# Rows of W2 formed by matmul from bf16 pieces, another W2 order, and chains moved between output tiles

### Which function is being tuned?

```
x = x + LN(attn(LN(x)));  x = x + LN(ffn(LN(x)))          # x: 2 x 8192 x 1024, float32
attn(x): v = x @ value_W.T
         stacked = [v] + [roll(v, -s, axis=1) for s in (-32,-16,-4,-1,1,4,16,32)]
         gates = sigmoid(x @ gate_W.T)                      # nine gates of 1024
         return LN(sum(stacked * gates)) * gamma + beta
ffn(x):  lt = x[:, 1:17]; even, odd = lt[:, ::2], lt[:, 1::2]
         m1 = (even[:, :4, :, None] * odd[:, :4, None, :]).reshape(B, 4096, 1024)
         m2 = (even[:, 4:, :, None] * odd[:, 4:, None, :]).reshape(B, 1024, 4096)
         h = gelu(x @ W1.T + scale * x @ m1.T + b1)
         return h @ W2.T + scale * h @ m2.T + b2
```

### What does the change do?

- W2's four rows are no longer broadcast by DMA. Each is split in three bf16 pieces (ScalarE rounds, GpSimd subtracts), stored to DRAM, and loaded back as 12 rows; a matmul with a matrix of ones and zeros sums the pieces and spreads the row over 128 partitions in `Op`, which the conversion reads. `w2t` is laid out block by block.
- W2 block 0 is loaded at group 40 into `hs`, which lies in `h`; two more buffers stage W2, and the order of buffers differs. Output tile 0 starts after block 24 of 32, and its second half after all. W1's last loads stand ahead of other loads.
- Chains 6 to 8 stand in another order beside output tiles 0 to 2.
- The first two weight groups run in two parts, the first before token tile 3 is there; evictions and normalizations of the first token tiles are reordered, and the weight loads of the start are issued later.
- The transpose of an accumulator by DMA is done in two halves.

```diff
 V_CUT = [(0, 512), (512, 896), (896, 1168)]
 G_CUT = [(0, 448), (448, 832), (832, 1040)]
 SB = 16512
+L1_AT = [(0, 0), (0, 2), (0, 4), (1, 0), (1, 2), (1, 4)]
 def _ap(t, off, dims):
...
-W2_SEQ = [0, 1, 9, 10, 11, 4, 2, 3, 7, 8, 5, 6, 0, 1, 9, 10, 7, 8, 5, 6, 0, 1, 9, 10, 5, 6, 0, 1, 5, 6, 0, 1]
+W2_SEQ = [12, 0, 1, 9, 10, 11, 4, 2, 3, 13, 7, 8, 5, 6, 0, 1, 9, 10, 11, 7, 8, 5, 6, 0, 1, 9, 10, 5, 6, 14, 1, 5]
 W2_SLOT = [3, 5, 7, 9, 1]
+W2_FREE = {3: 1, 16: 8, 20: 9, 28: 10}
 def w2_prev(i):
...
     an_d = nc.dram_tensor("an_d", [T_OWN, D], F32, kind="Internal")
     x1_d = nc.dram_tensor("x1_d", [T_OWN, D], F32, kind="Internal")
-    y2ls_d = nc.dram_tensor("y2ls_d", [32, D], F32, kind="Internal")
+    y2ls_d = nc.dram_tensor("y2ls_d", [16, D], F32, kind="Internal")
+    rs_d = nc.dram_tensor("rs_d", [12, D], BF16, kind="Internal")
     with contextlib.ExitStack() as outer:
         E = outer.enter_context
...
                 return 4 if j % 2 == 0 else 2
             return RING[(2 * (j - 5) + 1) % 3]
-        W2BUF = [S[1], S[2], HX[0], HX[1], HX[2], an[0], an[1]] + wq
+        W2BUF = [S[1], S[2], HX[0], HX[1], HX[2], an[0], an[1]] + wq + [hs, HX[3], S[4]]
         def w2_count(i):
...
                 e.dma_start(x1_d.ap()[i * 128:(i + 1) * 128, :], S[cx_of(i + 1)][:, :]).then_inc(s_x1[i % 2], 16)
             def load_e(n):
-                b = 1 if n in (1, 3, 5) else 0
-                if 2 <= n <= 5:
+                if n == 0:
+                    e.wait_ge(s_yst, 16)
+                    e.wait_ge(s_rt, 1)
+                elif n >= 2:
                     e.wait_ge(s_w1u, 8 * (n - 1))
-                elif n == 6:
-                    e.wait_ge(s_w2u, 8)
-                elif n == 7:
-                    e.wait_ge(s_x1[0], 48)
-                    e.wait_ge(s_y2, 6)
-                row = 2 * n if n < 4 else 16 + 2 * n
-                e.dma_start((S[4] if n == 7 else HX[3] if b else S[0])[:, :],
-                            _ap(y2ls_d, row * D, [[0, 128], [1, D]])).then_inc(s_e[2 if n == 7 else b], 16)
+                e.dma_start((HX[3] if n % 2 else S[0])[:, :],
+                            _ap(y2ls_d, 2 * n * D, [[0, 128], [1, D]])).then_inc(s_e[n % 2], 16)
+            def store_piece(n):
+                e.wait_ge(s_ry, n + 1)
+                e.dma_start(_ap(rs_d, 4 * n * D, [[D, 4], [1, D]]),
+                            _ap(rp[n % 2], 8 * D, [[2 * D, 4], [1, D]])).then_inc(s_rs[n], 16)
+            def load_pieces():
+                for n in range(3):
+                    e.wait_ge(s_rs[n], 16)
+                e.wait_ge(s_w1u, 24)
+                e.dma_start(Sb[0][0:12, :], rs_d.ap()[:, :]).then_inc(s_rl, 16)
             def load_w1(i):
                 if i >= 3:
...
                 e.dma_start(HX[i % 3][:, :], w1_d.ap()[i, :, :]).then_inc(s_w1s[i % 3], 16)
             def load_w2(i):
-                if i == 0:
+                if i == 1:
                     e.wait_ge(s_yt[1], yt(3))
-                elif i == 1:
+                elif i == 2:
                     e.wait_ge(s_x1[0], 32)
                     e.wait_ge(s_y2, 4)
-                elif i < 5:
-                    e.wait_ge(s_gmm, (172, 174, 177)[i - 2])
-                elif i < 8:
-                    e.wait_ge(s_w1u, (30, 31, 32)[i - 5])
-                elif i < 10:
-                    e.wait_ge(s_gmm, (179, 180)[i - 8])
-                elif i < 12:
-                    e.wait_ge(s_st[0], 128)
-                    e.wait_ge(s_st[1], 128)
-                else:
+                elif 3 <= i < 6:
+                    e.wait_ge(s_gmm, (172, 174, 177)[i - 3])
+                elif 6 <= i < 10:
+                    e.wait_ge(s_w1u, (30, 31, 32, 32)[i - 6])
+                elif 10 <= i < 12:
+                    e.wait_ge(s_gmm, (179, 180)[i - 10])
+                elif 12 <= i < 14:
+                    e.wait_ge(s_st[i - 12], 128)
+                elif i == 29:
+                    e.wait_ge(s_x1[0], 48)
+                    e.wait_ge(s_y2, 6)
+                elif i >= 14:
                     e.wait_ge(s_w2u, w2_prev(i) + 1)
                 b = W2_SEQ[i]
                 e.dma_start(W2BUF[b][:, :], w2_d.ap()[i, :, :]).then_inc(s_w2s[b], 16)
             def load_xr(i):
                 if i == 0:
-                    e.wait_ge(s_w2u, 32)
+                    e.wait_ge(s_w2u, 31)
                 else:
                     e.wait_ge(s_out, 16 * i)
                 e.wait_ge(s_x1[i % 2], 16 * (i // 2 + 1))
...
                     load_cx(3)
                 if g == 134:
                     store_x1(2)
+                if g == 40:
+                    load_w2(0)
                 if g == 137:
-                    load_w2(0)
                     load_w2(1)
+                    load_w2(2)
                 if g == 150:
                     store_x1(3)
+                    load_pieces()
                 if g == 153:
-                    load_w2(2)
+                    load_w1(29)
+                    load_w1(30)
                     load_ca(4)
                     load_cx(4)
-                    load_w1(29)
-                    load_w1(30)
+                    load_w2(3)
                 if g == 155:
-                    load_w2(3)
                     load_w1(31)
+                    load_w2(4)
                 if g == 157:
-                    load_w2(4)
-            for i in range(5, 8):
+                    load_w2(5)
+            for i in range(6, 13):
                 load_w2(i)
-            load_e(5)
-            load_w2(8)
-            load_w2(9)
             store_an(15)
-            for i in range(10, 15):
+            for i in range(13, 21):
                 load_w2(i)
-            load_e(6)
-            load_w2(15)
-            load_w2(16)
             store_x1(4)
-            for i in range(17, 21):
-                load_w2(i)
-            load_e(7)
             for i in range(21, 32):
                 load_w2(i)
             load_ca(5)
             load_xr(0)
-            e.wait_ge(s_w2u, 32)
+            e.wait_ge(s_rb, 4)
             e.dma_start(S[0][:, :], _ap(b2_d, 0, [[0, 128], [1, D]])).then_inc(s_b2, 16)
+            load_ca(6)
             load_cx(5)
-            load_ca(6)
             store_x1(5)
+            load_ca(7)
             load_cx(6)
             store_out(0)
             load_xr(1)
-            load_ca(7)
             store_x1(6)
             load_cx(7)
+            load_ca(8)
             store_out(1)
             load_xr(2)
-            load_ca(8)
             store_x1(7)
             load_cx(8)
+            load_ca(9)
             store_out(2)
             load_xr(3)
-            load_ca(9)
             for b in (1, 2):
                 i = 4 * b + 4
                 store_out(4 * b - 1)
...
             e.wait_ge(s_const, 2)
             e.tensor_copy(id_b[:, :], id_f[:, :]).then_inc(s_const, 1)
             load_w(1)
-            for i in range(4):
-                l1(i)
-                load_w(2 * i + 2)
-                load_w(2 * i + 3)
+            l1(0)
+            load_w(2)
+            l1(1)
+            load_w(3)
+            l1(2)
+            load_w(4)
+            load_w(5)
+            l1(3)
+            for g in range(6, 10):
+                load_w(g)
             for i in range(4, 10):
                 l1(i)
             for p in range(NG):
                 if p + 10 < NG:
                     load_w(p + 10)
+                if p == 20:
+                    e.memset(ind_f[:, :], 0.0).then_inc(s_ind, 1)
+                    for n in range(3):
+                        e.wait_ge(s_ind, n + 1)
+                        e.affine_select(out=ind_f[:, :], in_=ind_f[:, :], compare_op=AluOpType.not_equal,
+                                        fill=1.0, base=-4 * n, pattern=[[-1, 4]],
+                                        channel_multiplier=1).then_inc(s_ind, 1)
+                    e.wait_ge(s_ind, 4)
+                    e.tensor_copy(ind_b[:, :], ind_f[:, :]).then_inc(s_ind, 1)
+                if p == 97:
+                    e.wait_ge(s_ry, 1)
+                    e.tensor_tensor(rt[0:16, :], S[0][0:16, :], rp[0][0:16, :], SUB).then_inc(s_rt, 1)
+                if p == 99:
+                    e.wait_ge(s_ry, 2)
+                    e.tensor_tensor(rt[0:16, :], rt[0:16, :], rp[1][0:16, :], SUB).then_inc(s_rt, 1)
                 if p == 5:
                     e.wait_ge(s_te, F["l1", 9] + 1)
                     for c0, c1 in ((0, 1024), (32, 1136)):
...
                 r3(i + 1)
             chain(4)
-            chain(5)
+            r1(6)
+            r2(6)
+            r1(7)
+            r2(7)
+            r3(6)
             ro(0)
-            chain(6)
+            r1(8)
+            r2(8)
+            r3(7)
             ro(1)
-            chain(7)
+            r3(8)
             ro(2)
             for b in (1, 2):
                 ro(4 * b - 1)
...
                     t = e.transpose(T[f % 2][:, ko * 16:(ko + 1) * 16],
```

(195 more changed lines are left out.)

### Where does the old version spend its time?

The page is one execution under the profiler, slowest core; times in us unless marked ns, Lnnn a source line. Parts: engine busy times, 40 slices in busy tenths (PEclk is TensorE's granted clock), DMA queues, the critical chain, the costliest instruction groups (busy, mean ns, idle before and its releaser), DMA issues.

```text
span 1085.6 us, 15538 instructions; the slowest of 8 cores (1072.3 to 1085.6 us)
## 1 busy us (share of the span) xinstructions
PE 1034.9 (95%) x5423; PEld 533.3 (49%) x5472; DVE 639.4 (59%) x693; ACT 375.2 (35%) x464; POOL 257.2 (24%) x433
## 2 busy tenths in 40 slices
PE   3999999999999999999999899998999999999996
PEld 1566666666664444444444344343444444444442
DVE  2756566656655988888879896675543454320032
ACT  3635344444443443333333334003420243023200
POOL 4431223122211532243414030222221132110011
PEclk9999999999999999999999999998999999999998
DMA  9499786976779599997996679565342234210012
GB/s 209 113 187 156 120 123 99 147 112 101 111 106 193 111 156 187 228 153 201 211 224 162 217 230 306 172 174 165 98 136 98 84 105 118 74 67 20 1 59 77
DMA packets 107067, 152.28 MB, mean 140 GB/s; under 512 B 47920, under 2 KB 64304, under 8 KB 106992
## 3 DMA queue, kind: packets, MB, share of 16 engines
q1 hardware_dynamic: 41968, 98.86, 29.1%
q0 software_dynamic: 23040, 41.95, 26.2%
q10 hardware_dynamic: 41984, 10.49, 7.0%
HBM read 157.43 MB, written 25.30 MB: 168 GB/s over the span
## 4 chain that ended last, share of the span: by engine, by line
PE 74%; DMA 9%; DVE 8%; issue 3%; POOL 2%; ACT 2%; ACTq 1%; SPq 0%; DVEq 0%; POOLq 0%
PE G L720 40%; PE Hp L760 15%; PE Op L774 15%; DMA y2T<-Sb 3%; DMA an<-w 3%; PE G L702 2%; DMA HX<-w 2%; DVE w2t L940 1%; DMA xs<-xin 1%; DVE gb L857 1%; ACTq L1092 1%; DVE bnb L801 1%; DVE bnb L802 1%; DVE acc L866 1%; DVE S L903 1%
## 5 line engine op out<-in xcount | busy, mean ns | idle before, releaser
L720 PE MATMUL G<-y1B,wb 128*128 128x512 bf16 (+1 forms) x1319 | 278.2, 370 | 4.3 <-ACT gb L1190 2.9
L720 PE MATMUL G<-y1A,wb 128*128 128x347 bf16 (+1 forms) x1680 | 254.3, 313 | 2.6 <-ACT gb L1187 2.4
L760 PE MATMUL Hp<-y2T,w1t 128*128 128x512 bf16 x1000 | 225.3, 385 | 5.8 <-DMA y2T<-Sb 4.5
L774 PE MATMUL Op<-w2t,h 128*128 128x512 bf16 x1024 | 223.7, 381 | 4.3 <-DVE w2t L940 2.3
L720 PEld LDWEIGHTS G<-y1A,wb 128*128 128x128 bf16 x1680 | 163.2, 97 | 93.5 <-issue 4.1
L720 PEld LDWEIGHTS G<-y1B,wb 128*128 128x128 bf16 x1344 | 131.0, 98 | 148.5 <-issue 3.9
L857 DVE TENSOR_TENSOR gb<-gb,v 128x2048 f32<-128x2048 f32 x60 | 137.4, 2290 | 97.4 <-ACT gb L1187 76.9
L760 PEld LDWEIGHTS Hp<-y2T,w1t 128*128 128x128 bf16 x1024 | 101.5, 99 | 128.8 <-issue 11.5
L774 PEld LDWEIGHTS Op<-w2t,h 128*128 128x128 bf16 x1024 | 100.5, 98 | 126.8 <-issue 7.4
L866 DVE TENSOR_TENSOR acc<-acc,gb 128x1024 f32<-128x1024 f32 (+1 forms) x120 | 148.0, 1233 | 16.6 <-DVE gb L857 5.5
L552 POOL DMA_DIRECT2D wb<-wg x160 | 87.5, 548 | 285.4 <-PE G L720 272.0
(11 more groups left out here) (84 smaller groups left out, 612.9 us busy)
## 6 DMA issues: line engine op xcount, KB each, us to landing
wb<-wg POOLq DMA_DIRECT2D x160, 256.0 KB, 7.2
HX<-w SPq DMA_DIRECT2D x35, 512.0 KB, 7.7
xs<-xin SPq DMA_DIRECT2D x17, 512.0 KB, 6.3
an_d<-an SPq DMA_DIRECT2D x16, 512.0 KB, 5.5
S<-xo SPq DMA_DIRECT2D x16, 512.0 KB, 4.1
S<-an_d SPq DMA_DIRECT2D x16, 512.0 KB, 4.5
x_d<-S SPq DMA_DIRECT2D x16, 512.0 KB, 2.9
S<-x_d SPq DMA_DIRECT2D x16, 512.0 KB, 3.5
```

What stands on the lines that cost most here:

```text
L720: t = e.matmul(G[g % 2][:, b * 512:b * 512 + n], wb[g % NW][:, ko * 128:(ko + 1) * 128], src[:, ko * w + c:ko * w + c + n], start=(ko == 0 ...
L760: t = e.matmul(Hp[m % 3][:, :], w1t[:, ko * H + mg * 128:ko * H + (mg + 1) * 128], y2T[b % 2][:, ko * 512:(ko + 1) * 512], start=(ko == 0) ...
L774: t = e.matmul(Op[i % 2][:, oh * 512:(oh + 1) * 512], h[:, ko * 512 + sub * 128:ko * 512 + (sub + 1) * 128], _ap(w2t, oh * 16384 + ko * 25 ...
```

### How fast was the old version?

| | us |
|---|---|
| median of 3 runs | 1086.61 (1084.7 to 1088.83) |
| profiled execution | 1087.35 |
| span of its slowest core (core 4) | 1085.6 |
| spans of the eight cores | 1072.3 to 1085.6 |
| TensorE busy | 1034.9 (95%) |
| VectorE busy | 639.4 (59%) |
| ScalarE busy | 375.2 (35%) |
| GpSimd busy | 257.2 (24%) |

### Faster or slower?

Faster: a run takes 1.1% less time than it did.

The changed kernel takes 1071.81 us (median of 7 runs, 1070.21 to 1079.27), against 1086.61 us for the kernel before in the same sessions. The ratio is 0.989, with a 95% interval of 0.9851 to 0.9928. That is about 12 us by the ratio, and 14.8 us by the two medians. The profiled execution, of 1071.76 us, has spans of 1057.8 to 1070.2 us.

The account below looks back on a forecast made before the run. TensorE was taken as the bound, busy 1034.9 of 1085.6 us, so only pauses and lost clock could be won. 3.5 + 4.6 + 4 - 4 gave about 8 us, 1086.6 to 1078 or a little less; predicted 1077, range 1066 to 1084.

Parts of the forecast that it names:

- the end of the first layer: Last accumulation of layer 1: W1 load now first wins 3.8 plus 1.7 for the clock, less 0.9: 4.6 us.
- The start, taken as 3.5 us: Kernel start: three quarters of the first two weight groups fill later gaps of TensorE's 19.0 us waits; 3.5 us won.
- a 3.8 us wait for the last accumulation: End of first layer: TensorE's wait after VectorE waits 3.58 us for a queued W1 block; counted as won.
- the 0.9 us I allowed: End of first layer: cost of eight small row matmuls of 512 columns, subtracted from the gain there.
- W2, taken as 4 us: W2 conversion, limited by DMA: without four row broadcasts, TensorE's 2.3 us wait for the last block goes, with clock loss.
- the output tiles, taken as 4 us lost: Output tiles of block 0: a new pause with fallen clock replaces two old waits of 2.0 and 4.5 us; 4 us lost.
- The pause that I forecast: Tile 2 in block 0: first residual addition 32 us after W2, wanted 22 us after; TensorE pauses about 10 us.
- a balance of zero: W2 and output tiles of block 0 in the sum: 4 us won and 4 us lost.
- The clock, taken as 3.4 us lost behind the last wait: After the 4.5 us transpose wait in block 0's output tiles: clock at 0.66 for 10 us, 3.4 us lost.

### Why was the prediction right, and which of its steps were wrong?

The forecast was 1077 us in a range of 1066 to 1084, and the kernel took 1071.8 us (1086.6 before). The direction and the main mechanism, W2 freed from DMA, were right. That the number came out within 6 us is partly luck, as its wrong terms offset each other: by the medians of the cores the end of the first layer was 5.9 us too high, W2 and the output tiles together were 8.7 us too low, and 3.2 us more were not forecast at all.

**The main cause.** W2's rows no longer pass as four broadcasts of 0.5 MB through DMA while W2 itself loads. Waits for loads within the conversion fell from about 11 to 2.4 us, the conversion from 60.1 to 49.9 us, and TensorE's output tiles of block 0 from 66.4 to 59.3 us (medians of the cores). With W2 alone put back the kernel took 1084.96 us, ratio 0.9993 to the kernel before. That counts a loss too: with the old W2 the new order of chains costs 5.9 us. With the order of chains put back as well, the new W2 is worth 11.4 us (1079.08 us without it, 1067.67 us with it). With only the bytes of those broadcasts put back as useless traffic the conversion took 59.6 us again and the output tiles 69.4 us (the ratio, 0.9961, has an interval of 0.9902 to 1.0019 and does not settle it). Loading one W2 block early brought nothing (50.0 us and 0.9903 without it). That the bytes have the main part is shown; their exact share is not, since that run also had a wait of 2.7 to 4.3 us in the queue that the broadcasts' own kernel did not have. In the 10 us windows from 620 to 670 us whose DMA share is 0.97 or more, a core moves 322 GB/s (median over all cores, before and after; 252 to 396). The Trainium skill, in "DMA: Bandwidth & Descriptors", section "Bandwidth", says that with both cores of a memory domain streaming each gets roughly half of its bandwidth, about 358 GB/s; the trace is mostly below that, but two of 35 windows, with 390 and 396 GB/s, are above it, and no run here changed the number of cores.

**The start, taken as 3.5 us: right.** Three quarters of the first two groups ran in the gaps, and full-width groups began at 62.6 in place of 65.8 us. Whether all of it reaches the end is not shown: with the old start put back alone the kernel took 1074.85 us, but its ratio of 0.9902 can't be told from the changed kernel's 0.989, and its output tiles of block 0 took 57.0 in place of 59.3 us. With the old W2 and the old order of chains the start's gain was kept, as no later stage grew by more than 0.3 us.

**The end of the first layer, taken as 4.6 us won: wrong, and by the median of the cores in its sign.** I read a 3.8 us wait for the last accumulation off the slowest core and made it the kernel's. On the other cores it was 1.4 to 2.5 us. It fell to 0.3 or 0.4 us on all but one, while the eight row matmuls added about 2.2 us (1.03, 0.60 and 0.60 us in the timeline), not the 0.9 us I allowed. The stage grew from 57.7 to 59.0 us (median). In the slowest core of each run, which sets the kernel's time, it did shrink, from 63.0 to 60.3 us. The wait of 3.58 us for a late W1 block, on which this step rested, is gone: after 600 us VectorE waited for W1 in four cores before (up to 3.6 us) and in none after. With W2 and these loads put back alone, three cores waited 3.7 to 5.4 us there and needed 63.6 to 65.0 us for the stage. So in this stage the change helped the cores that were late, and cost the others 1.3 us. It did not end the earlier waits for W1: in three cores VectorE waited 23 to 26 us for W1 blocks over the whole kernel (1.5 to 19.7 us before), in the slowest core twice within the last groups (timeline of VectorE):

```profile
558.94 1.28 DVE L1015 SCALAR_TENSOR_TENSOR w1t<-S,oddT,HX 128x1024 bf16<-128x1024 f32 x1 [5.66 <-DMA HX<-w]
594.32 1.28 DVE L1015 SCALAR_TENSOR_TENSOR w1t<-HX,oddT,HX 128x1024 bf16<-128x1024 f32 x1 [2.87 <-DMA HX<-w]
```

At 563.5 us, soon after the first of these, TensorE began a wait of 2.88 us for an eviction. These are the cores that end last (1067.8 to 1070.2 us, four of the others 1057.8 to 1062.4 us), so the metric has a part that this change does not touch.

**W2, taken as 4 us, and the output tiles, taken as 4 us lost: mis-sized, both the same way.** The mechanism was right. The first residual addition does stand behind a chain whose input is loaded late, and it came 32.4 us after the last W2 pass (end of the pass at 669.4, tile 2 released at 701.9 us), where I had said about 32. But I had TensorE want it 22 us after that pass; as two tiles take 27.79 us, that put W2's end some 6 us after the first tile begins. It ended 2 us before (671.43 us against 669.4 us), so TensorE waited 2.7 us and not about 10 (0.7 to 5.8 us over the cores). The timeline of TensorE in the slowest core:

```profile
671.43 27.79 PE L860 MATMUL Op<-w2t,h 128*128 128x512 bf16 x128
701.89 27.79 PE L860 MATMUL Op<-w2t,h 128*128 128x512 bf16 x128 [2.67 <-DVE S L1055]
729.73 55.20 PE L832 MATMUL Hp<-y2T,w1t 128*128 128x512 bf16 x250
```

The pause that I forecast exists where W2 is slow: with the old W2 and the new order it is 12.98 us, and that kernel loses 5.9 us to the one with both old (1084.96 against 1079.08 us). With the new W2 and the old order the kernel took 1067.67 us: the reordering of chains is no part of the gain. The two steps together should have been 7.1 us won in this stage and 1.6 after it (medians), where I had a balance of zero.

**The clock, taken as 3.4 us lost behind the last wait: too much.** I took 10 us at a mean clock of 0.66 as 3.4 us. From there to the end the kernel before needed 333.3 us (median) where the changed one needs 331.7: 1.6 us, and 2.6 us in the slowest core, where the first 250 matmuls took 57.80 us in place of the 55.20 us shown above:

```profile
742.48 57.80 PE L760 MATMUL Hp<-y2T,w1t 128*128 128x512 bf16 x250 [4.54 <-DMA y2T<-Sb]
```

The window's mean also covered 2.5 us in which TensorE did nothing. A stretch of 256 matmuls of 512 columns without a pause takes 55.42 us, 216.5 ns each. The Trainium skill, in "TensorE: Matmul & The Clock Gate", section "Wait — 56ns, not 53.3ns?", gives 215.7 ns from start to start at the full clock, so the trace agrees: such stretches ran at the full clock, and the change had only the pauses and their clock to win.

**Not forecast: 3.2 us in the full-width groups.** Before, every core but none after waited 2.0 to 3.2 us in the first half of them for an eviction by ScalarE (the groups took at least 542.2 us on any core before). The kernel with only the new start and the halved transposes has this gain (539.7 us), and so has the changed kernel with the old start put back (540.5 us); neither has those waits on any core. So neither the start, nor W2, nor the order of chains is needed for it, and the halved transposes are what is left. That is shown by elimination only; no run had the halves alone.

### What carries over to other kernels?

Where a staging loop is limited by DMA, count every byte in its window: a row broadcast to 128 partitions moves as many bytes as a block of weights (512 KB here), and a small matmul can spread it from a few partitions for about 0.6 us of TensorE. A wait that is a difference of two chains (here 32 us of VectorE against 28 us of TensorE) moves one for one with their starts, so say when each starts before sizing it. Take each pause from all cores before adding it up, since the slowest core's page shows its own bad luck as well as the kernel's. And test parts in both orders: the new order of chains costs 5.9 us with the old W2 and about 2 us (by its stage) with the new one.

### What was not expected of the hardware?

Four transfers of 464 KB, whose data no pass needed, cost the conversion 9.7 us, where their bytes at the 310 GB/s of such a stretch are an estimated 6.1 us; 2.7 to 4.3 us, by core, can be the wait of the fourth for the third. In one core VectorE idled 8.73 us for a load behind them.

A pause of 2.67 us left the granted clock at 1.00 in the window around it (695 to 705 us), and in the kernel before one of 4.54 us was followed by 0.66 (740 to 750 us). On the eight cores before and in the run with the old order of chains, waits of up to 2.8 us for the transpose mostly left the rest of the kernel at 331.5 to 331.7 us, and those of 3.0 to 4.5 us gave 333.2 to 334.1 us; two waits of 2.5 us fell on the longer side.
